# Mixture keys: subtractions in alternating pairs, and the copy of the group maximum moved from VectorE to ScalarE

### What does this kernel compute?

```python
z = (keys[:, :, :, None] - mean[None, None, :, :]) / std
comp_lp = -0.5 * (z * z) - jnp.log(std) - 0.5 * LOG_2PI
key_mix = jax.nn.logsumexp(comp_lp + log_mix, axis=-1)
```

### What does the change do?

The twelve components of a group are six pairs. Now every other pair is VectorE's: 0 and 1, 4 and 5, 8 and 9; the other pairs are GpSimd's. VectorE subtracts the two of a pair one after the other, behind the second minimum of that pair. The squares that GpSimd makes are those of components 2 and 3 instead of 4 and 5. The exponentials follow two parts (pairs) behind instead of one. The copy of `neg_max` into PSUM is made by ScalarE, after the first squares of the next group and an exponential of the group before; the next group's first minimum reads `neg_max` from SBUF instead of the copy.

```diff
--- before.py
+++ after.py
@@ -538,12 +538,14 @@
 
     G = 12
     D = 6
-    SQUARES = (4, 6)
+    SQUARES = (2, 4)
     SQ = SQUARES[1] - SQUARES[0]
     PART = 2
     EXPS = D // PART + G - D
     POOLS = (G - D) // PART
     PARTS = G // PART
+    LAG = 2
+    MINE = [j for j in range(G) if j // PART % 2 == 0]
     LATE = PARTS - 2
     NG = C // G
     BLOCKS = 3
@@ -581,6 +583,10 @@
                 ch, g = ch - 1, g + NG
             return None if ch < 0 or (ch == BLOCKS and isinstance(g, int)) or ch > BLOCKS else (ch, g - by)
 
+        def exps_before(part):
+
+            return (part + 1) // 2 + part // 2 * PART
+
         def each_group(engine, step):
 
             for ch in range(BLOCKS + 1):
@@ -618,12 +624,12 @@
                                              bias=column(1, ch, g * G + j)).then_inc(squared, 1)
 
                 def exps(ch, g, par, n, part):
-                    if part * PART < D:
-                        act.wait_ge(off_dve, n * D + part * PART + PART)
+                    if part % 2 == 0:
+                        act.wait_ge(off_dve, n * D + part // 2 * PART + PART)
                         both = buf[:, par, part * PART:part * PART + PART, :]
                         nc.scalar.activation(both, both, ACT.Exp, scale=-1.0).then_inc(exped, 1)
                         return
-                    act.wait_ge(off_pool, n * POOLS + part - D // PART + 1)
+                    act.wait_ge(off_pool, n * POOLS + part // 2 + 1)
                     for j in range(part * PART, part * PART + PART):
                         nc.scalar.activation(buf[:, par, j, :], buf[:, par, j, :], ACT.Exp, scale=-1.0,
                                              bias=column(2, ch, g * G + j)).then_inc(exped, 1)
@@ -633,10 +639,16 @@
                     for part in range(PARTS):
                         if ch < BLOCKS:
                             squares(ch, g, par, n, part)
-                        if part == 0 and back(ch, g, 2):
-                            exps(*back(ch, g, 2), par, n - 2, PARTS - 1)
-                        if part > 0 and back(ch, g, 1):
-                            exps(*back(ch, g, 1), 1 - par, n - 1, part - 1)
+                        if part < LAG and back(ch, g, 2):
+                            exps(*back(ch, g, 2), par, n - 2, PARTS + part - LAG)
+                        if part >= LAG and back(ch, g, 1):
+                            exps(*back(ch, g, 1), 1 - par, n - 1, part - LAG)
+                        if part == 0 and back(ch, g, 1):
+                            act.wait_ge(lowered, n * G)
+                            if not isinstance(n, int) or n >= 2:
+
+                                act.wait_ge(off_dve, (n - 1) * D)
+                            nc.scalar.activation(snap[:], neg_max[:, 1 - par, :], ACT.Copy).then_inc(snapped, 1)
                         if part == 3 and back(ch, g, 1):
                             act.wait_ge(dropped, n)
                             if not isinstance(n, int) or n >= 2:
@@ -666,22 +678,14 @@
                         dve.wait_ge(dropped, n)
                         if isinstance(g, int) and g == 1 and ch > 0:
                             dve.wait_ge(kept_ready, ch)
-                    if j == 0 and (not isinstance(n, int) or n > 0):
-                        dve.wait_ge(snapped, n)
                     out = lowest[:] if j < G - 1 else neg_max[:, par, :]
                     if j == 0 and isinstance(g, int) and g == 0:
                         nc.vector.tensor_scalar(out, buf[:, par, j, :], column(2, ch, g * G + j), None, ALU.subtract)\
                             .then_inc(lowered, 1)
                     else:
                         nc.vector.scalar_tensor_tensor(out=out, in0=buf[:, par, j, :], scalar=column(2, ch, g * G + j),
-                                                       in1=lowest[:] if j else snap[:],
+                                                       in1=lowest[:] if j else neg_max[:, 1 - par, :],
                                                        op0=ALU.subtract, op1=ALU.min).then_inc(lowered, 1)
-
-                def snapshot(n, par):
-                    dve.wait_ge(lowered, (n + 1) * G)
-                    if not isinstance(n, int) or n > 0:
-                        dve.wait_ge(off_dve, n * D)
-                    nc.vector.tensor_copy(snap[:], neg_max[:, par, :]).then_inc(snapped, 1)
 
                 def take_off(ch, g, par, j):
                     nc.vector.scalar_tensor_tensor(out=buf[:, par, j, :], in0=buf[:, par, j, :],
@@ -690,13 +694,14 @@
 
                 def step(ch, g, par, n):
 
-                    if back(ch, g, 1):
-                        dve.wait_ge(snapped, n)
                     for j in range(G):
-                        if j < D and back(ch, g, 1):
-                            take_off(*back(ch, g, 1), 1 - par, j)
                         if ch < BLOCKS:
                             minimum(ch, g, par, n, j)
+                        if j == PART - 1 and back(ch, g, 1):
+                            dve.wait_ge(snapped, n)
+                        if j in MINE and j % PART == PART - 1 and back(ch, g, 1):
+                            for i in range(j - PART + 1, j + 1):
+                                take_off(*back(ch, g, 1), 1 - par, i)
                         if j == LATE * PART and back(ch, g, 1):
 
                             dve.wait_ge(alpha_ready, n)
@@ -705,8 +710,6 @@
 
                                 dve.wait_ge(log_ready, ch)
                             nc.vector.tensor_tensor(scaled[:], total[par][:], alpha[:], ALU.mult).then_inc(scaled_ready, 1)
-                    if ch < BLOCKS:
-                        snapshot(n, par)
                 nc.vector.memset(total[1][:], 0.0).then_inc(total_ready, 1)
                 each_group(dve, step)
                 dve.wait_ge(kept_ready, BLOCKS)
@@ -726,7 +729,7 @@
                     else:
                         nc.gpsimd.tensor_tensor(drop[:], neg_max[:, par, :], neg_max[:, 1 - par, :], ALU.subtract)\
                             .then_inc(dropped, 1)
-                    for j in range(D, G, PART):
+                    for j in range(PART, G, 2 * PART):
                         part = buf[:, par, j:j + PART, :]
                         nc.gpsimd.tensor_tensor(part, part, neg_max[:, par, :].unsqueeze(1).to_broadcast([P, PART, W]),
                                                 ALU.subtract).then_inc(off_pool, 1)
@@ -768,10 +771,10 @@
                 def sums(ch, g, par, first=False, logged=False):
                     n = ch * NG + g
                     for j in range(G):
-                        if j < D and j % PART == 0:
-                            pe.wait_ge(exped, n * EXPS + j // PART + 1)
-                        elif j >= D:
-                            pe.wait_ge(exped, n * EXPS + D // PART + j - D + 1)
+                        if j in MINE and j % PART == 0:
+                            pe.wait_ge(exped, n * EXPS + exps_before(j // PART) + 1)
+                        elif j not in MINE:
+                            pe.wait_ge(exped, n * EXPS + exps_before(j // PART) + j % PART + 1)
                         if j == 0 and not first:
 
                             pe.wait_ge(scaled_ready, n)
```

### Where does the old version spend its time?

One profiled execution on the slowest core, in us unless ns is written; L12 is line 12 of the kernel. 1 busy time (PEld: TensorE's weight loads), 2 busy tenths in 40 slices (PEclk: granted clock), 3 DMA queues, 4 the chain that ended last, 5 costly groups with the idle time before them and its releaser, 6 DMA issues. The chain is left out here.

```text
span 3263.7 us, 40482 instructions
## 1 busy us (share of the span) xinstructions
PE 2664.3 (82%) x11832; PEld 1420.6 (44%) x11833; DVE 2261.8 (69%) x2992; ACT 1833.9 (56%) x2286; POOL 1518.6 (47%) x979
## 2 busy tenths in 40 slices
PE   7669988899888889979838964995699996449997
PEld 4323333333333333322224444994322221449996
DVE  2599999999999999967557634113777763576665
ACT  0389999999999999946614531222266661012221
POOL 2188888798888988830000100552001111026664
PEclk9789999999999999979968985996789996669997
DMA  2120000000000000021104203672412200239985
GB/s 88 54 66 0 0 0 0 0 10 0 0 0 0 10 0 0 0 48 52 32 13 107 69 14 118 154 159 62 131 37 47 47 3 5 79 90 199 200 201 135
DMA packets 110014, 181.85 MB, mean 56 GB/s; under 512 B 29403, under 2 KB 84505, under 8 KB 108177
## 3 DMA queue, kind: packets, MB, share of 16 engines
q1 hardware_dynamic: 80100, 149.77, 17.4%
q0 software_dynamic: 24320, 27.78, 4.8%
q10 hardware_dynamic: 5484, 2.96, 0.4%
HBM read 143.07 MB, written 38.73 MB: 56 GB/s over the span
## 5 line engine op out<-in xcount | busy, mean ns | idle before, releaser
L782 PE MATMUL mk_total<-mk_buf,ident 128*128 128x512 f32 x2304 | 1052.6, 604 | 159.2 <-ACT mk_buf L628 90.7
L782 PEld LDWEIGHTS mk_total<-mk_buf,ident 128*128 128x128 f32 x2304 | 423.9, 191 | 779.7 <-issue 434.8
L676 DVE SCALAR_TENSOR_TENSOR mk_lowest<-mk_buf,tab,mk_lowest 128x1024 f32<-128x1024 f32 x480 | 616.6, 1284 | 55.6 <-ACT mk_buf L617 32.8
L731 POOL TENSOR_TENSOR mk_buf<-mk_buf,mk_neg_max 128x2048 f32<-128x2048 f32 x144 | 652.1, 4560 | 0.0
L617 ACT ACTIVATE mk_buf<-keys,tab 128x1024 f32<-128x1024 f32 x480 | 565.5, 1226 | 1.9 <-PEq L495 1.9
L1156 DVE TENSOR_REDUCE a_top<-a_slot 128x2 f32<-128x1024 f32 (+3 forms) x384 | 419.3, 1120 | 145.4 <-PE a_slot L1016 102.2
L1098 ACT ACTIVATE a_pt<-a_score 128x512 f32<-128x512 f32 (+3 forms) x768 | 374.8, 563 | 180.2 <-PE a_score L1037 68.6
L687 DVE SCALAR_TENSOR_TENSOR mk_buf<-mk_buf,tab,mk_snap 128x1024 f32<-128x1024 f32 x288 | 366.9, 1275 | 4.6 <-DVE mk_snap L684 3.7
L1738 PE MATMUL m_e_hid<-m_e_xrT,m_e_w 96*128 96x128 f32 (+1 forms) x2880 | 349.1, 278 | 0.0
L1738 PEld LDWEIGHTS m_e_hid<-m_e_xrT,m_e_w 96*128 96x128 f32 (+1 forms) x2880 | 337.9, 193 | 7.1 <-issue 3.7
L624 ACT ACTIVATE mk_buf<-mk_buf 128x2048 f32<-128x2048 f32 x144 | 274.4, 1906 | 94.3 <-DVE mk_buf L687 94.3
(11 more groups left out here) (303 smaller groups left out, 3015.2 us busy)
## 6 DMA issues: line engine op xcount, KB each, us to landing
m_e_w<-in_moe_w SPq DMA_DIRECT2D x120, 576.0 KB
a_ks<-k_pieces SPq DMA_DIRECT2D x144, 64.0 KB, 2.8
a_qs<-q_pieces SPq DMA_DIRECT2D x132, 64.0 KB, 2.7
q_pieces<-p_piece SPq DMA_DIRECT2D x72, 96.0 KB, 1.9
a_ks<-k_pieces SPq DMA_DIRECT2D x36, 192.0 KB
a_qs<-q_pieces SPq DMA_DIRECT2D x33, 192.0 KB
m_sums<-mk_zeros SPq DMA_DIRECT2D x16, 384.0 KB, 4.7
k_pieces<-p_piece SPq DMA_DIRECT2D x64, 96.0 KB, 1.9
```

The lines of the kernel that those rows point to most:

```text
L676: nc.vector.scalar_tensor_tensor(out=out, in0=buf[:, par, j, :], scalar=column(2, ch, g * G + j), in1=lowest[:] if j else snap[:], op0=ALU ...
L731: nc.gpsimd.tensor_tensor(part, part, neg_max[:, par, :].unsqueeze(1).to_broadcast([P, PART, W]), ALU.subtract).then_inc(off_pool, 1)
L782: mm = nc.tensor.matmul(total[par][:, w:w + 512], k["ident"][:], buf[:, par, j, w:w + 512], start=j == 0, stop=False)
```

### What were the times without the change?

| | before |
|---|---|
| time, median of 3 runs | 3266.57 us (3266.42 to 3270.79) |
| the profiled execution's own time | 3265.5 us |
| span of its trace | 3263.7 us |
| PE busy | 2664.3 us, 82% |
| VectorE (DVE) busy | 2261.8 us, 69% |
| ScalarE (ACT) busy | 1833.9 us, 56% |
| GpSimd (POOL) busy | 1518.6 us, 47% |

### What was expected?

ScalarE was to become the limit in the mixture keys: 26.09 - 25.3 = 0.8 us a group, times 47 is 38 us, giving 3229 us; with a little for left-over waits, 3231 us, range 3212 to 3256 us.

### Did it help?

Slower: a run takes 1.4% more time than it did.

The changed kernel takes 3311.66 us (median of 4 runs, 3294.99 to 3316.52) against 3268.68 us before: ratio 1.0135, 95% interval 1.0097 to 1.0172. It is slower, by 43 us.

The account below looks back on a forecast made before the run.

Parts of the forecast that it names:

- ScalarE's sum: ScalarE in each mixture-key group: 24.28 us of own work plus 1.04 us for the copy, 25.3 us, becoming the limit.
- the 1.81 us a group: ScalarE's idle wait for subtracted pairs in the mixture keys, 1.81 us a group, claimed to go in the new order.
- the sum for VectorE: VectorE in each mixture-key group: 19 operations, 8 x 1.45 us and 11 x 1.19 us, 24.7 us, down from 26.09.
- the 1.45 us kind: VectorE operations in the mixture keys that follow their own predecessor, priced at 1.45 us each, 8 counted in a group.
- GpSimd keeps the same work and had waits to spare: GpSimd in the mixture-key groups: its work unchanged and its waits enough to spare; no size given.
- The way to a slower time that I had named: ScalarE, waiting for the last minimum, keeps 1.81 us and pays the copy: 27.13 us a group, 3315 us; chance slower 0.08.

### Why was the prediction wrong?

The main cause of the slowdown: after the change the first of the twelve running minima that VectorE takes in each group has both its tensors in SBUF (the square and the last group's minimum), and it stands still while GpSimd runs instructions that read SBUF. It took about 3.35 us in 38 of 45 groups and 18.4 us in two, where it takes 1.28 us with the second input in PSUM. That is 38 x 2.07 + 2 x 17.2 us and about 1 us more, 114 us in all. With that input removed (each group then takes a minimum of its own) the kernel took 3219.56 us, ratio 0.9858 to the kernel before; with the input kept and GpSimd's work started behind that minimum, 3230.01 us, ratio 0.9883. The kernel before with nothing changed but that input took 3310.14 us, ratio 1.0135. The changed kernel stands at 1.0135 too.

Point by point. I had forecast 3231 us from two sums, one of ScalarE's work in a group and one of VectorE's.

- ScalarE's sum was right: 24.28 us of work and about 1.04 us for the copy, 25.3 us a group. The copy took 1.01 us, and with the first minimum set right the group took 25.13 us, ScalarE busy for 496.24 of 500 us.
- I had said that the 1.81 us a group in which ScalarE waited for subtracted pairs would go. That was right for the new order: with the first minimum short, ScalarE waited 0.0 us for subtracted pairs. In the changed kernel itself it waited 2.1 us a group, because VectorE was late.
- The step that failed is the sum for VectorE, 8 operations at 1.45 and 11 at 1.19 us, 24.7 us. It counted the first minimum as one more of the 1.45 us kind (an operation that follows its own predecessor), because operation and shape were those of the rows. Its spacing was 3.49 us in an ordinary group (749.47 to 752.96). 24.7 + 2.04 is 26.74, and ordinary groups took 26.6 to 26.7. The two groups with a long stall took 39.6 us each, 26 us more for the two. In none of the rows I went by did a VectorE operation have both tensors in SBUF; one side was always in PSUM. The diff showed the operand moving, and I read past it.
- I had written that GpSimd keeps the same work and had waits to spare. That was true in busy time and beside the point: what mattered was when GpSimd's instructions ran. The last minimum of a group releases GpSimd and the first minimum together.
- The way to a slower time that I had named, ScalarE keeping its waits and paying for the copy, gave 27.13 us a group and 3315 us. Measured were 27.20 and 3312. The number fits and the mechanism does not: in the changed kernel ScalarE's copy waited for the last minimum in only two of 48 groups, 6.4 us in all, and once the first minimum is short the waits for subtracted pairs are gone, with ScalarE's order unchanged.

These longer first minima (114 us) are more than the time between the changed kernel and the one without the second input, (27.20 - 25.13) x 47 = 97 us, presumably because ScalarE, at 25.13 us a group, would have been the limit for the rest anyway: VectorE's 24.7 us leave 0.43 us a group, about 20 us in all, which is of that size. It was not shown apart.

What stays open: why a waiting minimum sometimes gets in after one GpSimd instruction and sometimes only after five. In both long stalls of the changed kernel GpSimd had been running without a pause; what decides was not tried.

### What carries over to other kernels?

An operand's place belongs to its price: before moving a VectorE input from PSUM to SBUF, look at what the other input is and what GpSimd runs at that moment. Here the two instructions that met were released by the same semaphore; a later start of the one with slack (1.5 us of GpSimd here) turned a loss of 1.4% into a gain of 1.2%. And a rival whose number fits is not shown by that: look for the wait that it needs and take its supposed cause away.

### What did the runs show that I had not expected?

- A VectorE instruction that alone takes 1.29 us took 18.5 us, and 20.4 us in the kernel before with the operand alone: it stood still over several back-to-back GpSimd instructions and ended 1.09 us after the last of them. The Trainium skill ("SBUF — State Buffer", "Summary: rules for kernel authors") says that of a VectorE instruction with two SBUF inputs and a GpSimd instruction that reads SBUF, the second to issue is blocked until the first has finished. For an ordinary group that is what is seen: 3.35 us, the end of the one GpSimd instruction plus 1.09 us. The long stalls go beyond it, and the measurement decides.
- It works both ways: the GpSimd pair behind a late minimum took up to 5.56 us instead of 4.56, and a GpSimd conversion that met one took 1.91 us where it otherwise takes 1.04.
- The place of the instruction in the order decided its typical cost: with both inputs in SBUF the first minimum took 2.07 us longer right behind the last minimum of the group before, and 0 to 0.14 us longer in the old order, a copy and a subtraction later.
